# Moving the adjacency loads of an attention kernel from SyncE's DMA queue to one issued by ScalarE

## The chip, the cores and the metric

The kernel runs on one core of a Trainium2 chip. The metric is the device time of one execution in microseconds (us). In the profile PE is TensorE, DVE VectorE, ACT ScalarE, POOL GpSimd and SP SyncE, which here issues DMAs and waits, nothing else.

## The reference

Eight batches (B = 8) of 1024 rows with 512 features; 16 heads of 32 features. The adjacency matrix, float32, is added twice to the scores as a bias.

```python
def reference(x, adj, Wq, Wk, Wv, Wo):             # x (8,1024,512), adj (8,1024,1024)
    h = jnp.maximum(_layernorm(x, axis=-1), 0.0)
    q, k, v = (split_heads(h @ W.T) for W in (Wq, Wk, Wv))      # 16 heads of 32
    a = jnp.einsum('bhnd,bhmd->bhnm', q, k) * 512 ** -0.5 + (adj + adj)[:, None]
    row_nonzero = jnp.any(a != 0, axis=-1, keepdims=True)
    a = jnp.where(row_nonzero, a, -jnp.inf)
    p = jax.nn.softmax(a, axis=-1)
    p = jnp.where(jnp.isnan(p), 0.0, p)
    o = jnp.einsum('bhnm,bhmd->bhnd', p, v)
    return x + o.transpose(0, 2, 1, 3).reshape(8, 1024, 512) @ Wo.T
```

## The kernel before

The work on the scores is cut into 1024 units. A unit u is one head and one tile of 128 rows against all 1024 columns. Four heads make a group (HPG = 4, a group has UPG = 32 units: eight row tiles of four heads), four groups a batch (U = 128 units). So one adjacency tile (128 rows by 1024 columns, 512 KB as the page counts) serves four units in a row, and every tile is loaded once per group: 8 x 4 x 8 = 256 loads (TILES). `adj_sb` holds two tiles.

Every engine runs its own list, written out by hand, one slot per unit, and they meet at semaphores. In slot u:

- PE computes the scores of unit u + 2 (L594) into one of two pairs of PSUM banks, transposes the probabilities of unit u in two halves (`turn_probs`, L604), after every eighth unit multiplies eight units by v (`times_v`, L619), and then runs a part of a side piece: a projection of q, k or v (L648, L657), a transposed tile of the normalised x (L669), a small product (L664), or a part of the output projection (L681) of the batch before.
- DVE adds the adjacency tile to the scores and takes the row maximum (`bias_and_max`, L793), and copies the second half of the transposed probabilities out of PSUM (L803).
- ACT computes the exponential of unit u + 1 (`probs`, L724), copies the first half of the transposed probabilities of unit u (`copy_turned`, L733), and evacuates the side pieces (L742, L750, L752, L754).
- POOL splits float32 values into a high and a low part for PE, and in the first group of each batch sums each adjacency tile (`sum_adj`, L490).
- SP issues every DMA. Its list of a slot is, in this order: what a finished piece needs (`after_piece`: stores of k and q to DRAM, L299 and L301; the next weights, L276 and L280; the stores of y, L398), in every fourth slot the adjacency load (L338), the loads that spread k and q over the partitions (`k_stack`, four DMAs of 32 partitions each, L307; `q_stack`, likewise, L317), the stores of the heads' output (L345), loads of x (L322), and the inputs of the output projection, `x_res` and two `o_in` (L354, L358). The inputs of a piece are issued three slots before PE needs them (OUT_AHEAD).

An adjacency load may go out when its buffer is free: DVE has used the tile two before it in all four units (`s_max`), and in the first group POOL has read it too (`s_tree1`). It is placed in slots with u % 4 == 2 (LEAD = 2) and brings the tile of unit u + 6. In the kernel before, SP waits for both semaphores, and what stands behind on SP's list waits with it.

The output projection of a batch runs in slots 73 to 104 of the next batch, eight pieces of three slots. Each piece's `x_res` and `o_in` are issued in a slot with u % 4 == 2, behind that slot's adjacency load.

Of the kernel before, what the change touches and what calls it, by code (L numbers as in the profile page):

```python
# [28 lines left out]
P = 128  # L29
B, N, D, HEADS = 8, 1024, 512, 16  # L30
HD = D // HEADS
HPG = P // HD
G = HEADS // HPG
NT = N // P
# [23 lines left out]
UNITS, PRODUCTS_ALL, TILES = B * U, B * NP, B * G * NT  # L58
# [7 lines left out]
LEAD = 2  # L66
# [63 lines left out]
def before_units():  # L130
    return [(n, *p[1:]) for n, p in enumerate(PIECES) if not p[0]]
# [36 lines left out]
def adj_attention_block(nc, x, adj, wq, wk, wv, wo, y):  # L168
    with ExitStack() as ctx:
        def sb(name, shape, dt=F32):  # L170
            return ctx.enter_context(nc.sbuf_tensor(name, shape, dt))

        def sem(name):
            return ctx.enter_context(nc.semaphore(name))
# [19 lines left out]
        adj_sb = sb("adj_sb", [P, 2, N])  # L194
# [38 lines left out]
        s_adj = [sem("adj_loaded_0"), sem("adj_loaded_1")]  # L233
# [8 lines left out]
        s_qk, s_max, s_exp = sem("scores_ready"), sem("max_ready"), sem("probs_ready")  # L242
        s_tree1, s_tree2, s_leaf = sem("adj_read_by_gpsimd"), sem("tree_second_step"), sem("leaf_ready")
# [30 lines left out]
        def _(sp):  # L274
            def load_weights(which, g):
                sp.dma_start(w_proj[:, which].rearrange("p s c e -> p (s c e)").bitcast(F32),  # L276
                             w_split[which, g % G]).then_inc(s_wp[which], 16)

            def load_v_weights(half):
                sp.dma_start(w_v[:].rearrange("p s c e -> p (s c e)").bitcast(F32),  # L280
                             wv_split[half % VH]).then_inc(s_wv, 16)

            def store_split_weights(i):
                sp.wait_ge(s_whi, DC * (i + 1))
                sp.wait_ge(s_wlo, DC * (i + 1))
                if i < len(QK_WEIGHTS):
                    for g in range(G):
                        sp.dma_start(w_split[i, g].rearrange("p (s e) -> p s e", e=P),
                                     w_stage[i][:, :, g * P:(g + 1) * P].bitcast(F32)).then_inc(s_wst, 16)
                else:  # L290
                    for half in range(VH):
                        sp.dma_start(wv_split[half].rearrange("p (s e) -> p s e", e=VW),
                                     w_stage[i][:, :, half * VW:(half + 1) * VW].bitcast(F32)).then_inc(s_wst, 16)
# [33 lines left out]
                sp.wait_ge(s_bn, b * NT + t + 1)  # L327
                load_x(b, (t + 2) % NT)

            def load_adj(tile):  # L330

                if tile >= 2:
                    sp.wait_ge(s_max, HPG * (tile - 1))
                    b, t = divmod(tile - 2, NT * G)
                    if t < NT:
                        sp.wait_ge(s_tree1, b * NT + t + 1)
                b, t = tile // (NT * G), tile % NT
                sp.dma_start(adj_sb[:, t % 2, :], adj[b, t * P:(t + 1) * P, :]).then_inc(s_adj[t % 2], 16)  # L338

            def store_heads(n):  # L340

# [64 lines left out]
            for n, kind, g, i in before_units():  # L406
                if kind == "ln" and i % 2 == 0 and i // 2 <= len(QK_WEIGHTS):
                    store_split_weights(i // 2)
                if (kind, i) == ("ln", NT - 2):

                    sp.wait_ge(s_wst, 16 * (len(QK_WEIGHTS) * G + VH))
                    load_weights(0, 0)
                    load_weights(1, 0)
                    load_v_weights(0)
                    load_adj(0)
                    load_adj(1)
                after_piece(n, kind, g, i)
                if kind == "q":
                    stack_q(0, i)
                elif (kind, i) == ("k", 1):  # L420
                    stack_k(0)

            for u in range(UNITS + TAIL):
                g, s = divmod(u, UPG)
                b, ub = divmod(u, U)
                for n, kind, x_of, i in finished_at(u - 1):
                    after_piece(n, kind, x_of, i)
                if u % HPG == LEAD and u // HPG + 2 < TILES:
                    load_adj(u // HPG + 2)
                if g + 1 < B * G:  # L430
                    if s == STACK_Q[g % G]:
                        stack_q(g + 1, 0)
                    if s == STACK_K[g % G]:
                        stack_k(g + 1)
                    if s == UPG - 1:
                        stack_q(g + 1, 1)
                for n in product_at(6, u):
                    if n < DIRECT:
                        store_heads(n)
                if b + 1 < B:  # L440
                    if ub in (STATS - 3, STATS - 2):
                        load_x(b + 1, ub - STATS + 3)
                    if ub - 1 in range(STATS, STATS_END, STATS_STEP):
                        reload_x(b + 1, (ub - STATS) // STATS_STEP)
                for _, part, _, kind, x_of, i in parts_at(u + OUT_AHEAD):
                    if kind == "out" and part == 0 and x_of + 1 < B:
                        load_out_inputs(x_of, i)
                if u == END_LOADS:
                    load_end()
                for t, at in enumerate(X_END):  # L450
                    if u == at:
                        load_x_end(t)
# [265 lines left out]
        @block.scalar  # L718
        def _(act):
            def probs(u):  # L720

                n = u // PAIR
                act.wait_ge(s_max, u + 1)
                act.activation(prob[:, u % DEEP, :], prob[:, u % DEEP, :], ACT.Exp,  # L724
                               bias=neg_max[:, n % 2, u % PAIR:u % PAIR + 1], scale=-1.0,
                               accum_out=row_sum[:, n % 2, u % PAIR:u % PAIR + 1]).then_inc(s_exp, 1)

            def copy_turned(u):
                _, t, h = unit(u)
                act.wait_ge(s_turn, u * 2 + 1)  # L730
                if u and u % PAIR == 0:
                    act.wait_ge(s_pv1, u // PAIR)
                act.copy(probT[:, h, 0:4, (t % 2) * P:(t % 2 + 1) * P],  # L733
                         ps[:, 4, :].rearrange("p (c n) -> p c n", n=P)).then_inc(s_copy[0], 1)

            def evacuate(n, kind, g, i):

                if kind in ("out", "z"):
                    return
                act.wait_ge(s_piece, n + 1)  # L740
                if kind == "v":
                    act.copy(v_sb[:, g % VH, TPV * i:TPV * (i + 1), :], side_bank.rearrange("p (c n) -> p c n", n=VW)  # L742
                             ).then_inc(s_evac, 1)
                    return
                done = splits_before(n)
                whole = raw[:, done % RAWS, :]
                if done >= RAWS:
                    act.wait_ge(s_lo, done - RAWS + 1)
                if kind == "k":
                    act.activation(whole, side_bank, ACT.Copy, accum_out=k_sum[:, g % 2, i:i + 1]).then_inc(s_evac, 1)  # L750
                elif kind == "q":
                    act.mul(whole, side_bank, QSCALE).then_inc(s_evac, 1)  # L752
                else:
                    act.activation(whole, side_bank, ACT.Relu).then_inc(s_evac, 1)  # L754

            def copy_rec(n):
                act.wait_ge(s_rt, n + 1)
                if n:
                    act.wait_ge(s_olo, n)
                act.copy(o_norm[:], rec_out).then_inc(s_rc, 1)  # L760

            for k in range(4 * DC):
                w, ic = divmod(k, DC)
                act.wait_ge(s_wt, k + 1)
                act.copy(w_stage[w][:, HI * DC + ic, :], ps[:, k % 4, :]).then_inc(s_whi, 1)
            for n, kind, g, i in before_units():
                evacuate(n, kind, g, i)
            probs(0)
            for u in range(UNITS + TAIL):
                for n, kind, g, i in finished_at(u - 1):  # L770
                    evacuate(n, kind, g, i)
                if not beside_product(u - 1):
                    for w in units_of([u + 1]):
                        probs(w)
                if beside_product(u):
                    for w in units_of([u + 2]):
                        probs(w)
                for n in product_at(3, u):
                    copy_rec(n)
                for w in units_of([u]):  # L780
                    copy_turned(w)


        @block.vector
# [148 lines left out]
```

## Time and profile before

| | |
|---|---|
| median of 3 runs | 2948.39 us (2946.57 to 2948.81) |
| the profiled execution | 2958.7 us, span 2956.9 us |
| mean granted clock of TensorE | 0.968 of full |
| DMAs issued by SP at L338 | 256, 512.0 KB each |
| DMA traffic | 530.32 MB, mean 179 GB/s |

The profile is one execution. Engines other than SP have a busy time and, before each group of instructions, an idle time with what ended it. A DMA shows twice: as an issue on SP's own line (SPq, the time in which SP was held by issuing), and by its landing, when its semaphore was raised. The granted clock has two levels, 2.4 GHz (1.00) and 1.2 GHz (0.50), and the share given for a stretch is the mean over it.

### The profile page before, as it was taken

Reading aid. Unit: us, or ns where it says so; the run is one execution under the profiler, and the core shown is the slowest. Engines: PE = TensorE matmul, PEld = TensorE weight load, DVE = VectorE, ACT = ScalarE, POOL = GpSimd, SP = SyncE. Lnnn points to the kernel's source line nnn. Section 1 sums busy time; section 2 is a strip of 40 time slices with the busy share of each in tenths; the row PEclk is TensorE's granted clock in tenths of the full one; section 3 lists DMA queues with packets and bytes.
Section 4 is the critical chain, followed back from the end, with each engine's and each line's share of the span. In section 5 each row is a group of like instructions: output and inputs, shape, how many; then the busy total and the mean of one; then the engine's idle time right before and its main releaser. Section 6 shows DMA issues by size and latency. Waiting matters only on the chain.

```text
span 2956.9 us, 60277 instructions
## 1 busy us (share of the span) xinstructions
PE 2790.8 (94%) x23360; PEld 2252.9 (76%) x23360; DVE 2151.5 (73%) x4165; ACT 1969.1 (67%) x3537; POOL 745.3 (25%) x1078
## 2 busy tenths in 40 slices
PE   4799999999999999998999989999899999999998
PEld 3678777877878778787787878878778777878776
DVE  2477877777777777786777768778677777777775
ACT  2467876766766667676676667667677666767664
POOL 4221323122231222312223122332223222231100
PEclk7899999999999999999999999999999999999999
DMA  7485665676566756658458576486664876656562
GB/s 253 137 218 164 172 172 154 188 212 174 158 175 186 214 158 178 191 163 239 144 164 213 169 213 173 144 228 172 204 172 144 218 204 181 169 157 172 168 184 73
DMA packets 280474, 530.32 MB, mean 179 GB/s; under 512 B 21632, under 2 KB 119936, under 8 KB 278144
## 3 DMA queue, kind: packets, MB, share of 16 engines
q1 hardware_dynamic: 280192, 526.47, 62.9%
q8 instruction: 188, 3.08, 0.4%
q14 instruction: 94, 0.77, 0.1%
HBM read 404.75 MB, written 121.63 MB: 178 GB/s over the span
## 4 chain that ended last, share of the span: by engine, by line
PE 77%; DMA 12%; DVE 6%; SPq 2%; issue 2%; POOL 1%; ACT 1%; POOLq 0%; DVEq 0%
PE ps L604 25%; PE ps L619 14%; PE ps L594 13%; PE ps L648 11%; PE ps L657 6%; PE ps L681 5%; DMA o_in<-o_split 5%; DMA adj_sb<-in_adj 5%; DVE prob L793 3%; DVE probT L803 2%; PE ps L664 1%; SPq L317 1%; DMA x_ln<-in_x 1%; PE ps L629 1%; DMA q_split<-qf 1%
## 5 line engine op out<-in xcount | busy, mean ns | idle before, releaser
L793 DVE CUSTOM_DVE_ANT_0 prob<-ps,adj_sb 128x1024 f32<-128x1024 f32 x1024 | 1249.2, 1222 | 404.3 <-PE ps L594 343.0
L724 ACT ACTIVATE prob<-prob,neg_max 128x1024 f32<-128x1024 f32 x1024 | 1180.6, 1153 | 233.7 <-DVE neg_max L793 228.8
L604 PE MATMUL ps<-ident,prob 128*128 128x128 f32 x8192 | 1100.1, 277 | 50.3 <-DVE probT L803 44.6
L604 PEld LDWEIGHTS ps<-ident,prob 128*128 128x128 f32 x8192 | 961.8, 142 | 226.5 <-DVE probT L803 60.3
L803 DVE COPY probT<-ps 128x512 f32<-128x512 f32 x1024 | 703.6, 687 | 307.5 <-PE ps L619 182.0
L733 ACT COPY probT<-ps 128x512 f32<-128x512 f32 x1024 | 598.7, 585 | 468.3 <-PE ps L604 375.7
L594 PE MATMUL ps<-k_stack,q_stack 128*128 128x512 f32 x2048 | 672.7, 410 | 17.6 <-DMA q_stack<-q_split 17.1
L619 PE MATMUL ps<-probT,v_sb 128*32 128x256 f32 x8192 | 468.6, 381 | 0.0
L648 PE MATMUL ps<-hT_hi,w_proj 128*128 128x512 f32 x1024 | 449.7, 443 | 2.5 <-ACT raw L750 1.6
L594 PEld LDWEIGHTS ps<-k_stack,q_stack 128*128 128x128 f32 x2048 | 362.0, 193 | 73.6 <-issue 17.1
L619 PEld LDWEIGHTS ps<-probT,v_sb 128*32 128x32 f32 x8192 | 253.1, 110 | 200.2 <-issue 46.4
L681 PE MATMUL ps<-w_out,o_in 128*128 128x512 f32 x672 | 212.8, 441 | 49.0 <-DMA o_in<-o_split 49.0
L648 PEld LDWEIGHTS ps<-hT_hi,w_proj 128*128 128x128 f32 x1024 | 197.0, 193 | 59.0 <-issue 31.7
L657 PE MATMUL ps<-w_v,hT_hi 128*128 128x256 f32 x1024 | 211.4, 294 | 0.0
L648 PE MATMUL ps<-hT_lo,w_proj 128*128 128x512 f32 x512 | 204.7, 400 | 0.0
L546 POOL CAST o_hl<-o_norm 128x256 fp32r<-128x256 f32 x120 | 47.9, 399 | 609.7 <-DVE o_norm L868 609.7
L724 ACT ACTIVATION_READ_ACCUMULATOR prob<-prob,neg_max 128x1 f32 x1024 | 194.0, 189 | 0.0
L681 PEld LDWEIGHTS ps<-w_out,o_in 128*128 128x128 f32 x672 | 123.7, 205 | 67.8 <-issue 51.7
L657 PEld LDWEIGHTS ps<-w_v,hT_hi 128*128 128x128 f32 x1024 | 163.8, 191 | 6.2 <-issue 6.2
L523 POOL CAST qf<-raw 128x512 fp32r<-128x512 f32 x64 | 39.1, 611 | 464.7 <-ACT raw L752 449.0
L657 PE MATMUL ps<-w_v,hT_lo 128*128 128x256 f32 x512 | 149.9, 293 | 0.0
L523 POOL CAST kf<-raw 128x512 fp32r<-128x512 f32 x64 | 39.2, 612 | 399.2 <-ACT raw L750 396.0
(70 smaller groups left out, 1827.3 us busy)
## 6 DMA issues: line engine op xcount, KB each, us to landing
adj_sb<-in_adj SPq DMA_DIRECT2D x256, 512.0 KB, 5.6
k_stack<-k_split SPq DMA_DIRECT2D x128, 512.0 KB, 10.8
q_stack<-q_split SPq DMA_DIRECT2D x256, 256.0 KB, 6.8
x_ln<-in_x SPq DMA_DIRECT2D x132, 256.0 KB, 4.1
w_proj<-w_split SPq DMA_DIRECT2D x64, 512.0 KB, 5.6
k_split<-kf SPq DMA_DIRECT2D x64, 512.0 KB, 3.6
q_split<-qf SPq DMA_DIRECT2D x64, 512.0 KB, 6.6
o_split<-o_hl SPq DMA_DIRECT2D x120, 256.0 KB, 5.9
```

What stands on the lines that cost most here:

```text
L523: pool.tensor_copy(hi, whole).then_inc(s_hi, 1)
L546: pool.tensor_copy(hi, o_norm[:]).then_inc(s_ohi, 1)
L594: mm = pe.matmul(ps[:, 2 * (u % 2) + half, :], q_stack[:, h, t * P:(t + 1) * P], k_stack[:, g % 2, h, half * HALF:(half + 1) * HALF], star ...
L604: mm = pe.transpose(ps[:, 4 + half, c * P:(c + 1) * P], prob[:, u % DEEP, (4 * half + c) * P:(4 * half + c + 1) * P], ident[:])
L619: mm = pe.matmul(ps[h * HD:(h + 1) * HD, 6, 0:2 * P], v_sb[:, g // 2 % VH, c, (g % 2) * P + h * HD:(g % 2) * P + (h + 1) * HD], probT[:, h ...
L648: mm = pe.matmul(side_bank, w_proj[:, which, pw, c, :], hT[ph][:, c, i * HALF:(i + 1) * HALF], start=(k == 0), stop=(k == len(steps) - 1))
L657: mm = pe.matmul(side_bank[:, j * VW:(j + 1) * VW], hT[ph][:, c, rows], w_v[:, pw, c, :], start=(k % len(steps) == 0), stop=(k % len(steps ...
L681: mm = pe.matmul(side_bank, heads, w_out[:, pw, c, :], start=(k == 0), stop=(k == len(steps) - 1))
L724: act.activation(prob[:, u % DEEP, :], prob[:, u % DEEP, :], ACT.Exp, bias=neg_max[:, n % 2, u % PAIR:u % PAIR + 1], scale=-1.0, accum_out ...
L733: act.copy(probT[:, h, 0:4, (t % 2) * P:(t % 2 + 1) * P], ps[:, 4, :].rearrange("p (c n) -> p c n", n=P)).then_inc(s_copy[0], 1)
L793: dve.tensor_tensor_reduce(prob[:, u % DEEP, :], ps[:, 2 * (u % 2):2 * (u % 2) + 2, :].rearrange("p h m -> p (h m)"), adj_sb[:, tile % 2, ...
L803: dve.tensor_copy(probT[:, h, 4:8, (t % 2) * P:(t % 2 + 1) * P], ps[:, 5, :].rearrange("p (c n) -> p c n", n=P)).then_inc(s_copy[1], 1)
```

## The change

The load function moves from SP's list to ACT's. SP still issues the first two tiles, which wait for nothing; the other 254 are issued by ACT, after its copy of the turned probabilities in the same slots (u % 4 == 2). ACT now waits for the two semaphores. An engine that issues DMAs does so on a queue of its own, so the kernel has two such queues instead of one. All else is as it was, and the other transfers keep their order on SP.

```diff
-            def load_adj(tile):
-
-                if tile >= 2:
-                    sp.wait_ge(s_max, HPG * (tile - 1))
-                    b, t = divmod(tile - 2, NT * G)
-                    if t < NT:
-                        sp.wait_ge(s_tree1, b * NT + t + 1)
-                b, t = tile // (NT * G), tile % NT
-                sp.dma_start(adj_sb[:, t % 2, :], adj[b, t * P:(t + 1) * P, :]).then_inc(s_adj[t % 2], 16)
+            def load_first_adj(t):
+                sp.dma_start(adj_sb[:, t, :], adj[0, t * P:(t + 1) * P, :]).then_inc(s_adj[t], 16)
...
-                    load_adj(0)
-                    load_adj(1)
+                    load_first_adj(0)
+                    load_first_adj(1)
...
-                if u % HPG == LEAD and u // HPG + 2 < TILES:
-                    load_adj(u // HPG + 2)
...
@@ block.scalar
+            def load_adj(tile):
+
+                act.wait_ge(s_max, HPG * (tile - 1))
+                b, t = divmod(tile - 2, NT * G)
+                if t < NT:
+                    act.wait_ge(s_tree1, b * NT + t + 1)
+                b, t = tile // (NT * G), tile % NT
+                act.dma_start(adj_sb[:, t % 2, :], adj[b, t * P:(t + 1) * P, :]).then_inc(s_adj[t % 2], 16)
...
                 for w in units_of([u]):
                     copy_turned(w)
+                if u % HPG == LEAD and u // HPG + 2 < TILES:
+                    load_adj(u // HPG + 2)
```

In the order of instructions below, a line number is that of the kernel it belongs to: L338 of before is the adjacency load, in after it is the store of the heads (L345 of before); L317, L307, L301 and L276 are the same in both, L354 and L358 of before are L347 and L351 of after.

SP of the kernel before, at the end of a batch's first group, where `k_stack` and `q_stack` of a later group are issued together:

```order
381 L301 DMA q_split<-qf 256x1x512
382 L338 DMA adj_sb<-in_adj 128x1024
383 L307 DMA k_stack<-k_split 32x4x1024 x4
384 L317 DMA q_stack<-q_split 32x4x512 x4
385 L338 DMA adj_sb<-in_adj 128x1024
386 L345 DMA o_split<-o_hl 128x2x256
```

The same place on SP in the kernel after:

```order
373 L301 DMA q_split<-qf 256x1x512
374 L307 DMA k_stack<-k_split 32x4x1024 x4
375 L317 DMA q_stack<-q_split 32x4x512 x4
376 L338 DMA o_split<-o_hl 128x2x256
377 L301 DMA q_split<-qf 256x1x512
```

The two adjacency loads, one ahead of the eight stack loads and one behind them, are gone from the list.

SP of the kernel before, where the output projection's first inputs are issued (`x_res`, `o_in`):

```order
427 L301 DMA q_split<-qf 256x1x512
428 L338 DMA adj_sb<-in_adj 128x1024
429 L307 DMA k_stack<-k_split 32x4x1024 x4
430 L338 DMA adj_sb<-in_adj 128x1024
431 L345 DMA o_split<-o_hl 128x2x256
432 L354 DMA x_res<-in_x 128x512
433 L358 DMA o_in<-o_split 128x4x128 x2
434 L301 DMA q_split<-qf 256x1x512
```

The same place in the kernel after:

```order
407 L301 DMA q_split<-qf 256x1x512
408 L307 DMA k_stack<-k_split 32x4x1024 x4
409 L338 DMA o_split<-o_hl 128x2x256
410 L347 DMA x_res<-in_x 128x512
411 L351 DMA o_in<-o_split 128x4x128 x2
412 L301 DMA q_split<-qf 256x1x512
```

Two adjacency loads that stood ahead of `o_in` are gone; the rest keeps its order.

ACT of the kernel before, four slots early in the first batch (COPY of `probT` is `copy_turned`, ACTIVATE of `prob` is the exponential):

```order
58 L733 COPY probT<-ps 128x4x128
59 L724 ACTIVATE prob,row_sum<-prob,neg_max 128x1024
60 L733 COPY probT<-ps 128x4x128
61 L724 ACTIVATE prob,row_sum<-prob,neg_max 128x1024
62 L733 COPY probT<-ps 128x4x128
63 L724 ACTIVATE prob,row_sum<-prob,neg_max 128x1024 x2
```

The same place on ACT in the kernel after:

```order
63 L724 COPY probT<-ps 128x4x128
64 L715 ACTIVATE prob,row_sum<-prob,neg_max 128x1024
65 L724 COPY probT<-ps 128x4x128
66 L754 DMA adj_sb<-in_adj 128x1024
67 L715 ACTIVATE prob,row_sum<-prob,neg_max 128x1024
68 L724 COPY probT<-ps 128x4x128
69 L715 ACTIVATE prob,row_sum<-prob,neg_max 128x1024 x2
```

Between the copy of one unit and the exponential that follows, ACT now issues a load; this stands in every fourth slot.

## Rows read from the trace of the kernel before

**Rows 1.** The page, busy us of each engine (share of the span) and instructions.

```profile
PE 2790.8 (94%) x23360; PEld 2252.9 (76%) x23360; DVE 2151.5 (73%) x4165; ACT 1969.1 (67%) x3537; POOL 745.3 (25%) x1078
```

**Rows 2.** The page, the chain that ended last, shares by line.

```profile
PE ps L604 25%; PE ps L619 14%; PE ps L594 13%; PE ps L648 11%; PE ps L657 6%; PE ps L681 5%; DMA o_in<-o_split 5%; DMA adj_sb<-in_adj 5%; DVE prob L793 3%; DVE probT L803 2%; PE ps L664 1%; SPq L317 1%; DMA x_ln<-in_x 1%; PE ps L629 1%; DMA q_split<-qf 1%
```

**Rows 3.** Waits of PE, whole span: total us, times, longest us.

```profile
PE ps L681 <- DMA o_in<-o_split: 49.0, 13, 5.1
```

**Rows 4.** Waits of PE from 120 to 2700 us.

```profile
PE ps L604 <- DVE probT L803: 39.2, 36, 6.0
PE ps L604 <- ACT probT L733: 3.4, 8, 0.5
```

**Rows 5.** Waits, whole span: DVE for the adjacency tile.

```profile
DVE prob L793 <- DMA adj_sb<-in_adj: 50.8, 20, 7.2
```

**Rows 6.** Waits of PE from 160 to 200 us.

```profile
PE ps L604 <- DVE probT L803: 6.0, 1, 6.0
```

**Rows 7.** Timeline of SP, 491 to 497 us: start us, us, issue.

```profile
491.56 2.41 SPq L307 DMA_DIRECT2D k_stack<-k_split  x4
494.07 2.37 SPq L317 DMA_DIRECT2D q_stack<-q_split  x4
496.54 0.54 SPq L338 DMA_DIRECT2D adj_sb<-in_adj  x1
```

**Rows 8.** Stretches: length, PE, PEld, DVE, ACT, POOL busy us (instructions), PEclk, DMA share, GB/s.

```profile
500.00:505.00 5.00, 5.00 (x70) 3.39 (x74) 4.51 (x12) 3.39 (x6) 1.01 (x2) 1.00 1.01 209
645.00:650.00 5.00, 4.49 (x15) 3.83 (x16) 1.23 (x2) 0.70 (x2) 0.00 (x0) 0.50 1.06 380
```

**Rows 9.** The chain in order of time: start us, us, what.

```profile
496.54 16.71 DMA adj_sb<-in_adj
```

**Rows 10.** Timelines of DVE and PE at 513 us; in brackets idle us and what ended it.

```profile
513.38 1.22 DVE L793 CUSTOM_DVE_ANT_0 prob<-ps,adj_sb 128x1024 f32<-128x1024 f32 x1 [5.08 <-DMA adj_sb<-in_adj]
515.27 1.12 PE L604 MATMUL ps<-ident,prob 128*128 128x128 f32 x4 [3.86 <-DVE probT L803]
```

**Rows 11.** Stretches around two of the eight stalls behind an adjacency tile.

```profile
512.00:532.00 20.00, 16.73 (x123) 13.53 (x127) 15.04 (x29) 13.14 (x25) 7.63 (x11) 0.83 0.69 199
874.00:894.00 20.00, 18.27 (x147) 14.46 (x148) 15.48 (x30) 13.56 (x26) 7.41 (x11) 0.91 0.73 218
```

**Rows 12.** The stretch around one of the 13 stalls behind `o_in`.

```profile
642.00:662.00 20.00, 16.31 (x87) 14.01 (x88) 10.97 (x19) 10.68 (x20) 5.62 (x7) 0.83 0.68 223
```

**Rows 13.** The tile `adj_sb`: its issues on SP (min/median/max ns) and its landings.

```profile
L338 SPq DMA_DIRECT2D adj_sb<-in_adj x256: 327/376/1533, 53.3 to 2908.3; - x128
DMA to landing us min/median/max: 3.3/5.6/17.2
```

**Rows 14.** Waits of SP's queue, whole span.

```profile
SPq L338 <- DVE neg_max L793: 335.2, 142, 12.0
```

**Rows 15.** Timeline of SP from 624 to 639 us.

```profile
624.84 2.53 SPq L307 DMA_DIRECT2D k_stack<-k_split  x4
629.20 0.35 SPq L338 DMA_DIRECT2D adj_sb<-in_adj  x1
...
630.72 3.76 SPq L358 DMA_DIRECT2D o_in<-o_split  x2
634.58 4.62 SPq L301 DMA_DIRECT2D q_split<-qf  x1
```

**Rows 16.** The chain in order of time, at the first stall behind `o_in`.

```profile
631.20 14.18 DMA o_in<-o_split
```

**Rows 17.** Timeline of ACT, 456 to 460 us.

```profile
456.81 0.58 ACT L733 COPY probT<-ps 128x512 f32<-128x512 f32 x1
457.28 1.16 ACT L724 ACTIVATE prob<-prob,neg_max 128x1024 f32<-128x1024 f32 x1
...
458.42 0.58 ACT L733 COPY probT<-ps 128x512 f32<-128x512 f32 x1
```

**Rows 18.** Timeline of PE at 459 us.

```profile
459.59 0.60 PE L604 MATMUL ps<-ident,prob 128*128 128x128 f32 x4
```

## The prediction

> **What bounds the kernel now.** I read the engines' busy shares first: PE 94%, the others 73% or less [rows 1]. So the end is set by PE, and only what makes PE idle or slow can change it. Then the chain of waits by line: after the matmul groups come two transfers, `o_in` and `adj_sb`, 5% each [rows 2]; no other tile's transfer holds more than 1%. Third, PE's waits. It waits 49.0 us in 13 pieces for `o_in` itself [rows 3]. It never waits for `adj_sb` itself, but waits 39.2 us for DVE's copy of the turned probabilities [rows 4], and DVE waits 50.8 us in 20 pieces for `adj_sb` [rows 5], ahead of the bias-and-max of L793. PE's 39.2 us are mostly that wait passed on: the stretch from 160 to 200 us holds one piece of 6.0 us [rows 6], and asking for every stretch of 40 us in turn gives eight such pieces, one per batch (6.0, 3.9, 4.3, 3.7, 4.0, 3.8, 3.6, 3.9), together 33 us.
>
> One of them in detail. SP issues four `k_stack` and four `q_stack` loads from 491.56 us, then the adjacency load at 496.54 [rows 7]. All go into one queue, so the 0.52 MB tile stands behind 4 x 0.52 + 4 x 0.26 = 3.1 MB. In that stretch the DMA engines are full and move only 209 GB/s [rows 8]; 3.1 MB take 15 us, and the tile lands 16.71 us after its issue [rows 9]. DVE needed it at 513.38 - 5.08 = 508.3 us, and PE then idles 3.86 us [rows 10]. Its clock, at 2.4 GHz while it was busy, is granted at the lower level (1.2 GHz) for some us after that idle time. The granted share in 20 us around the stall is 0.83 in two of the eight batches and 0.91 in six [rows 11]: 2 x 20 x 0.17 + 6 x 20 x 0.09 = 17.6 us of PE's work lost besides the idle time. The `o_in` stalls have the same form: of the 20 us around each of the 13, eleven are at 0.83 and two at 0.91, one of the eleven is shown [rows 12]; so 11 x 3.4 + 2 x 1.8 = 41 us on top of 49.
>
> **The change, part by part, against the profiled execution's own 2958.7 us** (2956.9 us of span and 1.8 around it; it lies 10.3 us or 0.35% over the median 2948.4, so I subtract the sum from the median). A difference of 0.2%, 6 us, is about what a measurement can tell from none.
>
> *Adjacency tiles leave the stacks' queue: -51 us.* With a queue of its own the tile does not stand behind 3.1 MB. Estimate of its landing in the stretch above: the quickest landing of all is 3.3 us [rows 13], of which 0.52 MB at 380 GB/s, the rate of a good stretch [rows 8], are 1.4; 1.9 us are fixed. At half of 209 GB/s the data takes 5.0 us, so 7 us in all. ACT issues it at about 497; it is needed at 508.3, 11 us later. Even at half the share the stall goes. I take all of it: 33 + 18 = 51 us. Bounds: 0, if it lands no earlier, and 39 + 18 = 57, if the smaller ones of PE's 39.2 us go too. What is late next there is nothing that I can see: with the tile present, DVE's wait was for PE's scores, the usual one. Where no `times_v` stands between issue and use, a load has only three units of 2.1 us, 6 to 7 us, to land in; the median landing is 5.6 [rows 13]. I expect some waits under 1 us there and price them at nothing; the DVE waits of that size in the profile of before cost PE less than 1 us each.
>
> The Trainium skill, DMA: Bandwidth & Descriptors, section "Issuing engines are not separate DMA queues", speaks against this: transfers started by different engines run on the same DMA engines and interleave, so a second issuer saves only the issue time. By that sentence alone this term would be 0. The same page, section "Queues, rings and completion order", says that each DMA engine takes turns between queues packet by packet, which is what would let one tile pass 3.1 MB; by it the term stands. The trace of before has one queue and shows neither.
>
> *The wait behind the load leaves SP, and the load leaves the way of `o_in`: -40 us.* SP waited 335.2 us at L338 for DVE's maxima [rows 14]. All its other waits stay, so SP mostly waits at the next line; it gains something where it comes to `o_in`: in the stretch at 630 us SP had been free at 627.37 and could issue the output's inputs 1.8 us earlier. But the queue there is full (the two `o_in` issues take 3.76 us together [rows 15]), so an earlier issue alone brings nothing. What counts is bytes ahead of `o_in`: 2 x 0.52 MB of adjacency at the first stall of a batch (one just ahead of the four `k_stack` issues of 624.84, one at 629.20 [rows 15]), where the landing is 14.18 us after the issue [rows 16], and 0.52 MB at the second stall. If the DMA engines simply do the same work in another order, `o_in` lands when it did: gain 0. If the adjacency tiles travel beside the stacks at no cost, it lands 2.5 us (0.52 MB at 209 GB/s) earlier per tile, 7 x 5.0 + 6 x 2.5 = 50, all of the 49 us, and the clock's 41 with it. Stack loads write 32 partitions each and run at 209 GB/s with all DMA engines busy, while the 128-partition loads of the stretch after run at 380 [rows 8]; so something that the stacks alone press on is full, and a mix should move more than 209. I take 1.4 us per tile: 7 x 2.8 + 6 x 1.4 = 28 us of idle time, and 12 of the clock's 41, since a stall of half the length may still lower it. Sum 40, bounds -90 and, were the tiles to cut in front of `o_in`'s small packets, 13 x 1.4 = +18.
>
> *ACT gets 254 waits and issues: +8 us.* The wait on the maxima is met already, as ACT has just run `probs(u+1)`, which waits for the same one; POOL's reading of the tile was two units and more ago. Queued behind the issue on ACT are the exponential of unit u+2, the copy of unit u+1 and, at a piece's end, an evacuation; PE's next transposes wait for the copy. An issue takes SP 327 to 1533 ns, median 376 [rows 13]; 254 x 0.376 = 96 us of ACT's sequencer, and ACT is idle for 988 us [rows 1]. How exposed is it? In a dense stretch the copy begun at 456.81 is followed by an exponential with no gap, and the next copy, 458.42 + 0.58 = 459.00, ends [rows 17] 0.59 us before PE's transposes at 459.59 [rows 18]. So 0.38 us fits, unless an evacuation of 0.6 us has used the room. Half of the loads stand one unit ahead of a `times_v`, where PE is busy 3.6 us and ACT catches up; of the other half, 127, I let one in six pay in full: 21 x 0.38 = 8. Bounds: 0, if the sequencer issues while the copy still runs, and 127 x 0.38 = 48.
>
> Sum: -51 - 40 + 8 = -83, so 2948.4 - 83 = **2865 us**, 2.8% faster.
>
> **Rivals.**
> *B, all transfer stalls go*: the tiles travel for nothing beside the stacks, ACT pays nothing: -51 - 90 = -141, 2807 us. For it: 209 against 380 GB/s. Against: `o_in` still stands behind 2 MB of `k_stack` issued 6 us earlier.
> *C, only the adjacency stalls go*: the DMA engines are full there and the bytes are the same; `o_in` is as late as before or later, ACT pays 8 to 48: -51 + 8 is 2905, -51 + 18 + 30 is 2945; I put it at 2920. For it: SP held for 3.76 us by two `o_in` issues [rows 15], a queue that is full with other bytes.
> *D, the tile lands no earlier*, because the DMA engines serve what was issued first, whichever queue it is in: all stalls stay, ACT pays 0 to 8: 2952 us. For it: full DMA engines in that stretch. Against: nothing in the trace; it is only that one order over two queues would need someone to keep it. The Trainium skill's first sentence above (DMA: Bandwidth & Descriptors, "Issuing engines are not separate DMA queues") would make it so.
> *E, slower: ACT is held at the issue.* SP's issues stretch when the queue is full: 3.76 us for two, 4.62 us for one at 634.58 [rows 15]. If an issue on ACT is held by what fills SP's, ACT's exponentials and copies stand behind it and PE stops. At 1.53 us per issue, the longest on SP [rows 13], of which 0.59 is hidden [rows 17, 18]: 127 x 0.94 = 119, less 91 of gains: +28, 2976 us. It decides from a mean of 0.59 + 91/127 = 1.3 us per issue. Against it: ACT's own queue never holds more than two tiles, and half of SP's adjacency issues took 0.376 us or less [rows 13].
> The Trainium skill, Perfetto Trace Analysis, section "DMA Instruction — HWDGE (DVE, Sync)", says that the descriptor generator is shared and locked for one issue at a time. By it ACT could stand behind SP's 4.62 us issue; once in each of seven batches that is 7 x 4 = 28 us, a cost within case C. No row of before shows an issue on ACT.
>
> **How the numbers follow.** Forecast 0.52 (own range 2835 to 2900), B 0.13, C 0.17, D 0.06, E 0.12. Faster by over 0.2%: 0.52 + 0.13 + 0.16 = 0.81; within: D and the end of C, 0.07; slower: E, 0.12. Range for 8 in 10: 2820 to 2940, which leaves out E, D and the lower half of B, some 2 in 10.
>
> **What would show it.** Right: landings of the adjacency tiles with a longest value under 10 us; DVE's waits for `adj_sb` under 10 us in all; PE's waits for DVE's copy down from 39.2 to about 6; eight fewer stretches at 1.2 GHz; PE's wait for `o_in` at 20 us or so in place of 49; PE's waits for ACT's copy up from 3.4 [rows 4] to at most 12 us; issues on ACT of about 0.4 us. Wrong: `o_in` waits of 49 or more (C), landings of 14 us and more (D), or ACT issues above 1.3 us with PE waiting for ACT (E).

## The result, and the profile after

The changed kernel takes 2934.9 us (median of 8 runs, 2927.14 to 2940.47) against 2948.6 (8 runs). The ratio is 0.995, 95% interval 0.9935 to 0.9964: faster by 0.5%, or 14 us, where 83 were forecast. The profiled execution took 2933.6 us, 25 less than that of before, which lay 10 over its median.

Waits of the kernel after, whole span (engine, line, waited for: total us, times, longest us), the lines that answer to [rows 3 to 5]. L595 is the transposes (L604 of before), L672 the output projection (L681), L795 the bias and maximum (L793), L724 ACT's copy (L733):

```profile
PE ps L595 <- DVE probT L805: 43.9, 51, 3.9
PE ps L672 <- DMA o_in<-o_split: 38.0, 13, 3.7
PE ps L595 <- ACT probT L724: 4.0, 10, 0.5
DVE prob L795 <- DMA adj_sb<-in_adj: 45.3, 17, 4.7
```

In the kernel before, PE's waits for the two copies were, over the whole span as well:

```profile
PE ps L604 <- DVE probT L803: 44.6, 50, 6.0
PE ps L604 <- ACT probT L733: 4.0, 10, 0.5
```

DVE waits for the adjacency tile almost as long as before, 45.3 us for 50.8, and PE behind it 43.9 for 44.6. Yet the tile's landing did improve; the view of the tile, against [rows 13]:

```profile
L754 ACTq DMA_DIRECT2D adj_sb<-in_adj x254: 334/334/399, 108.1 to 2883.7; - x127
DMA to landing us min/median/max: 3.3/4.4/12.5
```

Median 4.4 us for 5.6, longest 12.5 for 17.2. So the waits must have moved. Taking the stretches one by one, the stall of unit 28 (units and slots are counted from the start of their batch), which stood in every batch of before, is gone or at most 1.0 us of DVE's time; a new one of 4.0 to 4.7 us stands at unit 120 of the first seven batches, and one of 2.3 to 4.1 us at unit 40 in three. One of the new ones, in the timelines of SP, ACT, DVE and PE of the kernel after (start us, us; in brackets idle us and what ended it):

```profile
395.83 1.75 SPq L307 DMA_DIRECT2D k_stack<-k_split  x4
397.80 0.59 ACT L724 COPY probT<-ps 128x512 f32<-128x512 f32 x1 [0.30 <-PE ps L595]
397.81 0.33 ACTq L754 DMA_DIRECT2D adj_sb<-in_adj  x1
409.91 1.22 DVE L795 CUSTOM_DVE_ANT_0 prob<-ps,adj_sb 128x1024 f32<-128x1024 f32 x1 [4.18 <-DMA adj_sb<-in_adj]
411.80 1.12 PE L595 MATMUL ps<-ident,prob 128*128 128x128 f32 x4 [3.43 <-DVE probT L805]
```

The same place (slot 114 of the first batch) in the kernel before, SP's and ACT's timelines:

```profile
399.11 0.82 SPq L338 DMA_DIRECT2D adj_sb<-in_adj  x1
401.73 1.74 SPq L307 DMA_DIRECT2D k_stack<-k_split  x4
403.52 0.59 ACT L733 COPY probT<-ps 128x512 f32<-128x512 f32 x1 [0.30 <-PE ps L604]
```

Measured from ACT's copy of slot 114, `k_stack` goes out at the same point in both, 1.8 and 2.0 us ahead. The tile went out 4.4 us ahead of that copy on SP, before `k_stack`; on ACT it goes out with the copy, behind `k_stack`, and has 4.4 us less. A `times_v` stands in slot 112, and ACT reaches this copy only after it, while DVE had freed the buffer before it.

And a queue of its own did not carry the tile past `k_stack` at once. The DMA view of the kernel after, in two windows, 398 to 403 us and 404 to 407 us (queue: packets, MB, share of the 16 engines; q1 is SP's queue, q10 ACT's):

```profile
q1 hardware_dynamic: 314, 1.16, 98.6%
...
q10 hardware_dynamic: 91, 0.37, 50.2%
q1 hardware_dynamic: 100, 0.36, 48.2%
```

From 398 to 403 us not one packet of ACT's queue moved; from 404 to 407 the two queues share one to one. In order of time, the chain of waits shows the whole delay:

```profile
397.81 11.97 DMA adj_sb<-in_adj
```

`o_in` is better by 11 us, 38.0 for 49.0: the first stall of the seven batches fell from 30.5 us in all to 20.5, the second from 18.5 to 17.5. PE's clock costs less too. Summing the granted clock's stretches at 1.2 GHz behind the first 125 us, half their length is 62 us before and 39 after. This is an estimate of the work lost, and it takes PE to be busy throughout; PE's busy time fell by 15 us, from 2790.8 [rows 1] to

```profile
PE 2776.1 (95%) x23360; PEld 2238.7 (76%) x23360; DVE 2149.8 (73%) x4165; ACT 1965.8 (67%) x3537; POOL 743.8 (25%) x1078
```

Their number hardly fell (23 to 20), but they are shorter: of the 20 us around a first `o_in` stall, the share is 0.91 after for 0.83 before [rows 12]:

```profile
636.00:656.00 20.00, 17.41 (x101) 15.02 (x101) 12.93 (x22) 11.49 (x21) 4.92 (x7) 0.91 0.70 234
```

### The profile page after: what moved, and what is told of

Same layout as the page of the kernel before. It is cut to its first block, busy times and chain, and to the rows that moved or that the text cites. A ratio compares the mean times of both kernels' runs of the same rounds, so it can differ in the third digit from the quotient of the medians.

```text
span 2931.8 us, 60277 instructions
## 1 busy us (share of the span) xinstructions
PE 2776.1 (95%) x23360; PEld 2238.7 (76%) x23360; DVE 2149.8 (73%) x4165; ACT 1965.8 (67%) x3537; POOL 743.8 (25%) x1078
## 3 DMA queue, kind: packets, MB, share of 16 engines
q1 hardware_dynamic: 243616, 393.29, 48.8%
q10 hardware_dynamic: 36576, 133.19, 14.6%
## 4 chain that ended last, share of the span: by engine, by line
PE 78%; DMA 12%; DVE 6%; issue 1%; SPq 1%; POOL 1%; ACT 1%; POOLq 0%; DVEq 0%
PE ps L595 25%; PE ps L610 15%; PE ps L585 13%; PE ps L639 11%; PE ps L648 6%; PE ps L672 5%; DMA o_in<-o_split 5%; DMA adj_sb<-in_adj 5%; DVE prob L795 3%; DVE probT L805 2%; PE ps L655 1%; DMA x_ln<-in_x 1%; PE ps L620 1%; PE ps L660 1%; DVE o_norm L870 0%
## 5 line engine op out<-in xcount | busy, mean ns | idle before, releaser
L795 DVE CUSTOM_DVE_ANT_0 prob<-ps,adj_sb 128x1024 f32<-128x1024 f32 x1024 | 1248.7, 1221 | 384.4 <-PE ps L585 328.9
L595 PE MATMUL ps<-ident,prob 128*128 128x128 f32 x8192 | 1095.1, 276 | 49.5 <-DVE probT L805 43.9
L595 PEld LDWEIGHTS ps<-ident,prob 128*128 128x128 f32 x8192 | 956.5, 142 | 227.2 <-DVE probT L805 59.9
L724 ACT COPY probT<-ps 128x512 f32<-128x512 f32 x1024 | 597.8, 584 | 446.5 <-PE ps L595 349.6
L585 PEld LDWEIGHTS ps<-k_stack,q_stack 128*128 128x128 f32 x2048 | 360.0, 192 | 73.8 <-issue 18.2
L672 PE MATMUL ps<-w_out,o_in 128*128 128x512 f32 x672 | 206.8, 431 | 38.0 <-DMA o_in<-o_split 38.0
L672 PEld LDWEIGHTS ps<-w_out,o_in 128*128 128x128 f32 x672 | 119.7, 199 | 56.0 <-issue 40.7
```

What stands on the lines that cost most here:

```text
L585: mm = pe.matmul(ps[:, 2 * (u % 2) + half, :], q_stack[:, h, t * P:(t + 1) * P], k_stack[:, g % 2, h, half * HALF:(half + 1) * HALF], star ...
L595: mm = pe.transpose(ps[:, 4 + half, c * P:(c + 1) * P], prob[:, u % DEEP, (4 * half + c) * P:(4 * half + c + 1) * P], ident[:])
L672: mm = pe.matmul(side_bank, heads, w_out[:, pw, c, :], start=(k == 0), stop=(k == len(steps) - 1))
L724: act.copy(probT[:, h, 0:4, (t % 2) * P:(t % 2 + 1) * P], ps[:, 4, :].rearrange("p (c n) -> p c n", n=P)).then_inc(s_copy[0], 1)
L795: dve.tensor_tensor_reduce(prob[:, u % DEEP, :], ps[:, 2 * (u % 2):2 * (u % 2) + 2, :].rearrange("p h m -> p (h m)"), adj_sb[:, tile % 2, ...
```

## The experiments

Theory P (place): a tile is late when ACT reaches its load after a stack was issued; its own queue helps only against what lies far back. Rival S: SP, freed of its wait, runs ahead and fills the DMA engines. For how the DMA engines serve two queues: H (a head start of fixed size for what is in flight, then one to one), F (fair from the start), O (oldest first over both queues). For `o_in`, W: the DMA engines are full there, whatever the order.

### e1: ACT's loads earlier in its list

```diff
+                if u % PAIR == 6 and u // HPG + 2 < TILES:
+                    load_adj(u // HPG + 2)
                 for w in units_of([u]):
                     copy_turned(w)
-                if u % HPG == LEAD and u // HPG + 2 < TILES:
+                if u == LEAD or (u >= PAIR and u % PAIR == 0 and u // HPG + 2 < TILES):
                     load_adj(u // HPG + 2)
```

> The changed kernel with ACT's adjacency loads placed earlier in its list: those of slots u % 8 == 2 go out after the copy of slot u % 8 == 0, those of u % 8 == 6 just ahead of that slot's copy. Theory P (place): the new stalls of 4 us at unit 120 of seven batches, and the smaller ones at unit 40, come from ACT reaching the load 4 to 5 us later than SP did, behind four k_stack loads that SP had issued 2 us before. Then the DVE waits for adj_sb fall from 45.3 us to under 12, PE's waits for DVE's copy from 43.9 to about 15, seven to ten stretches of 1.2 GHz go, and the time falls by 35 to 45 us, from 2935 to about 2895. Theory S (SP runs ahead): the stacks go out earlier because SP no longer waits for the maxima; then only part of the 45.3 us goes, and the time stays above 2925. The waits for o_in (38.0 us) stay under both.

Measured: 2880.7 us, ratio to before 0.9771 (0.9758 to 0.9784). No wait of DVE for the tile is left. The view of the tile in e1, who waited for it:

```profile
  POOL tree L481: 63.8, 16
...
DMA to landing us min/median/max: 3.3/5.0/12.1
```

PE's waits in e1, and then ACT's and SP's timelines at the same place:

```profile
PE ps L672 <- DMA o_in<-o_split: 36.5, 14, 4.3
...
PE ps L595 <- DVE probT L807: 10.9, 40, 0.6
```

```profile
390.85 0.34 ACTq L754 DMA_DIRECT2D adj_sb<-in_adj  x1
394.60 1.75 SPq L307 DMA_DIRECT2D k_stack<-k_split  x4
```

The tile is issued 3.75 us ahead of `k_stack`. PE's waits behind DVE fall by 43.9 - 10.9 = 33.0 us, and the clock's cost from 39 to 16 us, nine stretches for 20; together 56 us, and the time fell by 54. P expected 35 to 45; more of the clock came back than it had allowed. S is not needed. The landings did not get shorter (median 5.0): they start in time.

### e2: SP waits as before, issues nothing there

```diff
+                if u % HPG == LEAD and u // HPG + 2 < TILES:
+                    tile = u // HPG + 2
+                    sp.wait_ge(s_max, HPG * (tile - 1))
+                    tb, tt = divmod(tile - 2, NT * G)
+                    if tt < NT:
+                        sp.wait_ge(s_tree1, tb * NT + tt + 1)
```

> The changed kernel, ACT still issues the tiles, but SP waits for the same two semaphores as before at the same places of its list and then issues nothing there. Theory P (place): k_stack went out at the same point of the batch before and after, so nothing changes at unit 120: 4 us stalls in seven batches, DVE waits for adj_sb of 45 us, time within 6 us of the changed kernel's 2935. Theory S (SP runs ahead): the stalls at unit 120 go and the time is 2900 or less. If SP's freedom had helped o_in, PE's waits for o_in rise from 38 towards 49 us here.

Measured: 2930.6 us, 0.9939 (0.9919 to 0.9958), the same as the changed kernel. DVE's waits in e2 and SP's issue of `k_stack` at the place above:

```profile
DVE prob L801 <- DMA adj_sb<-in_adj: 41.5, 16, 4.6
```

```profile
395.92 1.75 SPq L307 DMA_DIRECT2D k_stack<-k_split  x4
```

`k_stack` goes out at 395.92 for 395.83, and the stalls of unit 120 are all there. S falls. PE's wait for `o_in` is 41.4 us for 38.0, so SP's freedom is worth little.

### e3: the last k_stack of a batch behind the tile

```diff
-STACK_K, STACK_Q = (18, 2, 2, 18), (21, 18, 18, 22)
+STACK_K, STACK_Q = (18, 2, 2, 20), (21, 18, 18, 22)
```

> The changed kernel with one number of the table changed: the last group's k_stack loads go out in slot 116 of a batch instead of 114, that is behind ACT's load of slot 114. Theory P: the tile of unit 120 then has the DMA engines ahead of 2 MB of k_stack, its landing falls from 12 to about 4 us, the seven stalls of 4 us with their clock are gone and the time is about 35 us lower, near 2900; the waits at unit 40 (10 us in all) stay. If the tile is late for another reason (weights or k_split loads in the same stretch), the stalls stay and the time is 2935.

Measured: 2895.7 us, 0.983 (0.9815 to 0.9846). The seven stalls at unit 120 are gone, with no change at ACT. In their place come smaller ones at unit 124, 0.5 to 2.6 us: SP reached the new slot only at 403.52 us, right ahead of `q_stack`, and the next tile stands beside both. The waits at unit 40 stay too, about 10 us of DVE's time in all, as expected.

```profile
403.52 2.45 SPq L307 DMA_DIRECT2D k_stack<-k_split  x4
406.52 2.49 SPq L317 DMA_DIRECT2D q_stack<-q_split  x4
```

So it is the order of tile and `k_stack` that makes the stall, from whichever side it is changed.

### e4: what a second queue gives, measured by itself

> No attention is computed: only loads, in eight cases repeated three times, and a copy of x to y. In each case SP issues n loads and ACT, some 2 us later, one 0.52 MB tile on its own queue: alone (n = 0), two, four and eight k_stack loads of 4 KB rows into 32 partitions, eight of 2 KB rows (half_rows, 2 MB in twice as many packets as four), four loads of 128 partitions (wide); behind and ahead issue the tile on SP after or before four stacks. Theory H (head start): each DMA engine has a fixed number of packets of the older queue taken up already, about 16 of 4 KB, and only then takes turns one to one; then the tile lands after about 3 us alone, about 5 beside two, 11 beside four and still 11 beside eight, and in half_rows clearly earlier than beside four (fewer bytes in as many packets). Theory F (fair from the start): 6 to 7 us beside four and eight alike. Theory O (older first, whichever queue): beside eight about 20 us, twice the value beside four.

The tile's landing in each case, three times each, whole lines of the DMA view (issuer, count, KB, median us to landing):

```profile
tile_alone<-in_adj ACTq DMA_DIRECT2D x3, 512.0 KB, 3.2
tile_two<-in_adj ACTq DMA_DIRECT2D x3, 512.0 KB, 6.1
tile_four<-in_adj ACTq DMA_DIRECT2D x3, 512.0 KB, 10.7
tile_eight<-in_adj ACTq DMA_DIRECT2D x3, 512.0 KB, 11.1
tile_half_rows<-in_adj ACTq DMA_DIRECT2D x3, 512.0 KB, 8.4
tile_wide<-in_adj ACTq DMA_DIRECT2D x3, 512.0 KB, 7.1
tile_behind<-in_adj SPq DMA_DIRECT2D x3, 512.0 KB, 11.3
tile_ahead<-in_adj SPq DMA_DIRECT2D x3, 512.0 KB, 3.5
```

Beside four and beside eight stacks the landing is the same, which speaks for H: O would have doubled it, F given 6 to 7 us. Ahead of the four stacks on SP's queue the tile lands after 3.5 us.

Behind them on SP's queue it lands after 11.3, on ACT's queue beside them after 10.7. Even these 0.6 us are not a gain: they are about the difference in the time of issue. The issues of one case of each:

```profile
21.54 1.74 SPq L215 DMA_DIRECT2D stack<-in_adj  x4
23.81 0.33 ACTq L230 DMA_DIRECT2D tile_four<-in_adj  x1
89.65 1.75 SPq L215 DMA_DIRECT2D stack<-in_adj  x4
91.45 0.58 SPq L218 DMA_DIRECT2D tile_behind<-in_adj  x1
```

ACT's tile goes out 2.3 us after the first stack's issue and SP's 1.8 us after it, so both land about 13 us after that issue. Against 2 MB the second queue gains nothing. Against 4 MB it does: beside eight stacks the tile lands 11.1 us after its issue, while the last stack lands 21 us after it. A tile behind all eight on SP's own queue was not run; by these numbers it would have come some 10 us later than on ACT's, an estimate.

Where the time goes, in one `four` case: from the tile's issue at 23.81 us to its first packet (23.81 to 29.93), and from 30 to 33 us:

```profile
DMA packets 377, 1.35 MB, mean 221 GB/s; under 512 B 47, under 2 KB 47, under 8 KB 377
q1 hardware_dynamic: 376, 1.35, 104.5%
...
q10 hardware_dynamic: 101, 0.41, 52.2%
q1 hardware_dynamic: 97, 0.37, 49.6%
```

For 6.1 us after the issue only SP's queue moved: 376 packets, of which 47 are under 512 B and 329 are rows of 4 KB, 20 or 21 for each of the 16 DMA engines. A tile alone begins to move 1.0 us after its issue, so some 5 us of this is waiting. The kernel shows the same: at 397.81 us, too, ACT's first packet came 5.9 us after the issue, behind 20 rows per engine.

The number of packets that go first is nearly constant in these cases, but not quite. Beside four loads into 128 partitions (`wide`), about 20 rows of 4 KB per engine went first too, but in 3.5 us, and the tile lands after 7.1; with rows of 2 KB and the same 2 MB (`half_rows`), 27 to 30 of them went in 4.3 us, and it lands after 8.4. So neither the bytes nor an exact number of packets sets it. Nor do these cases show where the rows ahead are held: taken up already by the DMA engines, as H has it, or waiting where SP's and ACT's descriptors are made.

The rule quoted ahead, from the Trainium skill (DMA: Bandwidth & Descriptors, "Queues, rings and completion order"), that each DMA engine takes turns between queues packet by packet, agrees with the second window (52% and 50%). The 6.1 us before it are longer than one such turn as the page puts it, typically 9 to 17 descriptors, if a descriptor is one row of the profile, which no run here shows. The other rule, of "Issuing engines are not separate DMA queues", agrees in that the sum of traffic is what it was, 62.9% of the engines' span before and 48.8 + 14.6 = 63.4% after, and in that the tile gains nothing against four stacks. Against eight stacks the tile comes earlier than they end, by more than the time of an issue.

### e8 and e5: the same view of o_in

e8 is e1 with the inputs of each batch's first output piece issued in slot 62, ahead of `k_stack` in slot 66:

```diff
+                if b and ub == 62:
+                    load_out_inputs(b - 1, 0)
                 for _, part, _, kind, x_of, i in parts_at(u + OUT_AHEAD):
-                    if kind == "out" and part == 0 and x_of + 1 < B:
+                    if kind == "out" and part == 0 and x_of + 1 < B and i:
                         load_out_inputs(x_of, i)
```

> e1 with only the first output piece's inputs issued in slot 62; q_stack stays in slot 82. Theory P: of the 14 o_in waits the seven first ones (about 20 of 36.5 us) go with their clock, the second ones stay: about 2881 - 30 = 2850, halfway between e1 and e5. If the first inputs were late for another cause than the k_stack ahead of them, no change against e1.

Measured: 2839.7 us, 0.963 (0.9611 to 0.965), 41 under e1; 31 were expected. PE's waits for `o_in` in e8:

```profile
PE ps L674 <- DMA o_in<-o_split: 13.2, 8, 2.4
```

e5 also takes `q_stack` behind the inputs of the later pieces:

```diff
-STACK_K, STACK_Q = (18, 2, 2, 18), (21, 18, 18, 22)
+STACK_K, STACK_Q = (18, 2, 2, 18), (21, 18, 23, 22)
```

> e1 (ACT's loads placed earlier) with the two stalls behind o_in treated by order on SP: the inputs of each batch's first output piece are issued in slot 62, ahead of the k_stack loads of slot 66, and the q_stack loads of slot 82 go out in slot 87, behind the inputs of the pieces whose issue stands in slots 82 and 86. Theory P (what stands ahead in SP's own queue sets the landing): the o_in waits of 36.5 us fall below 10 and about twelve of the stretches at 1.2 GHz go with them, 1.7 to 3.4 us each, so 50 to 65 us: 2880.7 falls to about 2825. Theory W (the DMA engines are full there whatever the order): the o_in waits move to other pieces or to q_stack, and the time stays above 2865.

Measured: 2827.0 us, 0.9584 (0.9566 to 0.9603), the fastest of all. PE does not wait for `o_in` at all, and its waits from 120 to 2700 us are down to

```profile
PE ps L597 <- DVE probT L809: 8.5, 31, 0.9
PE ps L597 <- ACT probT L726: 3.4, 8, 0.5
```

One stretch at 1.2 GHz is left behind the first 125 us. The expectation of 2825 was met. W falls: `o_in` was late because of what stood ahead of it in SP's queue, and the DMA engines had room for it earlier.

### e6 and e7: the same by order alone, on one queue

e6 is the kernel before with one number changed; e7 is e6 with the two changes for `o_in`.

```diff
-STACK_K, STACK_Q = (18, 2, 2, 18), (21, 18, 18, 22)
+STACK_K, STACK_Q = (18, 2, 2, 18), (27, 18, 18, 22)
```

> The kernel before, all transfers on SP's one queue, with one number of the table changed: the q_stack loads of each batch's first group go out in slot 27 instead of 21, behind the tile of slot 26. Theory P: the tile then has 2 MB of k_stack ahead of it and not 3.1 MB, lands about 12 us after its issue and is needed after 12; the eight stalls at unit 28 (33 us of PE and 18 of its clock) go or shrink below 1 us each, and the time falls from 2948 to about 2900 without a second queue. If q_stack is then late for its own use at unit 32, PE waits for q_stack instead and the time stays near 2948.

> e6 with the treatment of o_in as in e5 (first inputs in slot 62, q_stack of slot 82 in slot 87), all on SP's queue. Theory P: about 2948 - 48 - 60, near 2840; what is left above e5 is the gain of the second queue proper, under 20 us. A theory in which the second queue itself carries the gain has e7 above 2880.

Measured: e6 2925.3 us, 0.9918 (0.9899 to 0.9938); e7 2886.2 us, 0.9794 (0.977 to 0.9817). PE's and DVE's waits in e6:

```profile
PE ps L594 <- DMA q_stack<-q_split: 35.2, 8, 18.2
PE ps L604 <- DVE probT L803: 12.5, 41, 1.3
DVE prob L793 <- DMA adj_sb<-in_adj: 9.3, 10, 2.0
```

The stall at unit 28 is gone (PE behind DVE 12.5 us for 44.6), but half of it came back as seven waits for `q_stack`, 35.2 - 18.2 = 17.0 us. The expectation of 2900 named this outcome and gave it too little. In e7 the stalls come back in one more place: DVE waits 30.3 us for the tile, in six batches 3.1 to 4.7 us at unit 72. e7 missed its expectation: P had 2840, with under 20 us left for the second queue, and it stays 59 us behind e5, on the side named for a second queue that carries the gain itself.

PE's waits in e7, whole span, show what the 59 us are:

```profile
PE ps L596 <- DMA q_stack<-q_split: 35.5, 8, 18.2
PE ps L606 <- DVE probT L805: 30.1, 50, 4.0
```

Against e5 (17.8 and 12.2 us, whole span) that is 18 us for `q_stack`, which e7 issues in slot 27 to keep it out of the tile's way, 18 us behind the tile at unit 72, and the rest the clock: eight stretches at 1.2 GHz for one. But e7 also lacks e1's earlier tile loads, so the runs do not show how much of the 59 us the second queue is worth; it is an upper bound against these orders, and a better order on one queue was not searched for.

## Why the prediction was wrong

The measured 2934.9 us lie just inside the range of 2820 to 2940, but by luck: none of the signs named for being right came true for the tile (longest landing 12.5 us for under 10, DVE's waits 45.3 for under 10, three fewer stretches at 1.2 GHz for eight).

*What bounds the kernel*: right. The idle time of PE that could be removed was the tile's and `o_in`'s, and with both removed and the clock with them (e5) the time fell by 4.2%; the time given for all stalls gone (B), 2807 us, was 20 us too low.

*Adjacency tiles leave the stacks' queue, -51 us*: this step failed, and with it most of the forecast. The stall at unit 28 went as it said, but "What is late next there is nothing that I can see" held for that place alone. I worked out when ACT issues one tile (slot 26, where ACT and SP are within 1 us of each other) and took the other slots to be alike. At slot 114, SP had issued the tile 4.4 us ahead of ACT's copy and ahead of `k_stack`. The rows for it were in the trace: SP's timeline of that stretch beside ACT's. There `k_stack` now goes out 2.0 us ahead of the tile, and DVE waits 4.0 to 4.7 us in each of seven batches, where the prediction had priced later waits at nothing. Net, DVE's wait fell by 5.5 us, and PE's behind it by 0.7. e1 and e3 show the cause from both sides, e2 excludes the rival.

*The estimate of 7 us for a landing at half share*: it left out the head start. A landing beside 2 MB of stacks takes 10.7 us (e4), and 11.97 in the kernel. At unit 28 it did little harm (DVE waits at most 1.0 us), with 11 us to spare and `k_stack` issued 6 us earlier.

*`o_in`, -40 us*: the direction held, the size did not. Idle time fell by 11 us, not 28. The term of 1.4 us for each tile out of the way was too large: the first stalls, with two tiles each, fell by 10.0 us together (0.7 us per tile), the second by 1.0 (0.2 us). No run takes the tiles' bytes alone out of the way; e2, where SP waits as before, has 3.4 of the 11 us back (41.4 for 38.0), a small difference between two profiles. What else made the gain stays open. SP also came to `o_in` hardly earlier, 5.6 us after the first `k_stack` issue for 5.9, not 1.8 us earlier, and its two issues are still held behind the stacks. SP's and ACT's timelines of after, to be read against [rows 15], and the chain, against [rows 16]:

```profile
618.25 3.18 SPq L307 DMA_DIRECT2D k_stack<-k_split  x4
...
623.88 4.33 SPq L351 DMA_DIRECT2D o_in<-o_split  x2
624.46 0.34 ACTq L754 DMA_DIRECT2D adj_sb<-in_adj  x1
```

```profile
624.36 13.91 DMA o_in<-o_split
```

13.91 us for 14.18. The clock gave back 22 us in all by half the length of its stretches, for 30 forecast (18 + 12), though nearly as many stalls remain.

*ACT, +8 us*: measured 0. The issue starts with the copy, 397.81 against 397.80, and its 0.33 us are over before the copy's 0.59; the lower bound was the right one. PE waits 4.0 us for ACT's copy in both kernels.

*Rivals*: none was right. C named a smaller gain, 2920, for other reasons; `o_in` was not its cause. D was wrong about the mechanism and right that a separate queue alone would gain little against 2 MB. E did not occur, nor did ACT stand behind a held issue of SP: the longest issue on ACT was 399 ns, and in the stretch just shown ACT issued in 0.34 us at 624.46 while two issues of SP took 4.33. The missing rival was the place: what the moved instruction stood ahead of, and how much later its new engine reaches it.

## What to carry to other kernels

A transfer that moves to another engine's list changes its time of issue, at every place separately: list for each slot when the old and the new engine get there, and which large transfer goes out between the two. Put the small urgent load ahead of the bulk rather than trust a second queue to overtake it. When one periodic stall is removed, look at the other slots of the period before the gain is booked.

## What the runs showed of the hardware

- A tile issued on an idle second queue beside a busy one does not start at once: 6.1 us passed in e4 and 5.9 in the kernel, in which about 20 packets of 4 KB per DMA engine of the older queue went, then the queues shared one to one (50.2% and 48.2%). Landing 10.7 us beside 2 MB, 11.1 beside 4 MB, 3.2 alone.
- Against 2 MB of older traffic the second queue brought the tile no earlier than a place behind it on the same queue: both landed 13 us after the first stack's issue.
- An issue on ACT takes 0.33 us and runs while ACT's copy executes (397.81 us against 397.80 to 398.39); SP's held issues (4.33 us for two) did not hold ACT's, longest 0.40 us.
- PE's stalls behind `o_in`, 1.8 to 3.7 us in the kernel after, were mostly followed by 3.4 us at 1.2 GHz; before, at 2.4 to 5.1 us, mostly by 6.8 us. Whether the shorter stall is the reason was not tried.
